# Group norm's reciprocal root: one power on GpSimd in place of a small VectorE sequence, with a new order of steps

### Which function is being tuned?

```python
ret = jnp.einsum('bhst,bhtd->bhsd', scores, v)
mu = jnp.mean(ret, axis=-1, keepdims=True)
var = jnp.var(ret, axis=-1, keepdims=True)
ret = (ret - mu) * jax.lax.rsqrt(var + EPS)      # per token and head, 16 heads of 16
y = jax.nn.silu(h @ wg) * ret @ wo
x = x + y
...
x = x + _L0_ffn_ref(_layernorm(x, axis=-1), ...)          # f2 in the kernel
x = x + _L0_attn_b_ref(_layernorm(x, axis=-1), ...)       # the scan
x = x + _L0_ffn_ref(_layernorm(x, axis=-1), ...)          # f3 in the kernel
```

### Which lines change?

The Newton sequence goes from VectorE; one power with exponent -0.5 on GpSimd takes its place, and the instructions for the sum of squares and EPS stay on VectorE. Every engine's list of steps is in a new order, and the lists are cut at another place (a step now begins where the first layer norm is turned). The depth of the pipeline in chunks stays.

```diff
-        rscr, rvar, rstd = (sb(name, [P, TT * HEADS]) for name in ("rscr", "rvar", "ret_rstd"))
+        rvar, rstd = sb("rvar", [P, TT * HEADS]), sb("ret_rstd", [P, TT * HEADS])
...
-        def dve_group_root(dve, c):
+        def dve_group_var(dve, c):
             dve.wait_ge(ret_squared, c + 1)
-            done = (3 * NEWTON + 2) * c
             nc.vector.tensor_reduce(rvar[:], squares.rearrange("p (h e) -> p h e", e=DH),
                                     AX_X, ALU.add).then_inc(ret_var, 1)
             dve.wait_ge(ret_var, 2 * c + 1)
             nc.vector.tensor_scalar(rvar[:], rvar[:], 1.0 / DH, EPS, ALU.mult, ALU.add).then_inc(ret_var, 1)
-            dve.wait_ge(ret_var, 2 * c + 2)
-
-            nc.vector.tensor_scalar(rstd[:].bitcast(I32), rvar[:].bitcast(I32), 1, None,
-                                    ALU.logical_shift_right).then_inc(ret_root, 1)
-            dve.wait_ge(ret_root, done + 1)
-            nc.vector.tensor_scalar(rstd[:].bitcast(I32), rstd[:].bitcast(I32), -1.0, float(0x5F3759DF), ALU.mult,
-                                    ALU.add).then_inc(ret_root, 1)
-            for step in range(NEWTON):
-                dve.wait_ge(ret_root, done + 3 * step + 2)
-                nc.vector.tensor_tensor(rscr[:], rstd[:], rstd[:], ALU.mult).then_inc(ret_root, 1)
-                dve.wait_ge(ret_root, done + 3 * step + 3)
-                nc.vector.scalar_tensor_tensor(rscr[:], rscr[:], -0.5, rvar[:], ALU.mult,
-                                               ALU.mult).then_inc(ret_root, 1)
-                dve.wait_ge(ret_root, done + 3 * step + 4)
-                nc.vector.scalar_tensor_tensor(rstd[:], rscr[:], 1.5, rstd[:], ALU.add,
-                                               ALU.mult).then_inc(ret_root, 1)
 
         def dve_group_scale(dve, c):
             dve.wait_ge(g_scaled, c + 1)
-            dve.wait_ge(ret_root, (3 * NEWTON + 2) * (c + 1))
+            dve.wait_ge(ret_root, c + 1)
...
+        @per_chunk
+        def pool_group_root(pool, c):
+            pool.wait_ge(ret_var, 2 * (c + 1))
+            after(pool, ret_gated, c)
+            nc.gpsimd.tensor_tensor(rstd[:], rvar[:], const("half")[:, 0:1].to_broadcast([P, TT * HEADS]),
+                                    ALU.pow).then_inc(ret_root, 1)
```

More of the change, by code:

```diff
@@ L1082, in pe_step @@
         def pe_step(pe, i, low):
[L1083 to L1096, removed]
             pe_norm_turn(pe, i, n1)
@@ L1101, in pe_step @@
             pe_collect(pe, i - 3, 7)
+            pe_gate_up(pe, i - 1, f1, 2, True)
+            pe_down(pe, i - 1, f1, 0)
+            pe_gate_up(pe, i - 1, f1, 3, True)
             pe_queries(pe, i)
-            pe_gate_up(pe, i - 1, f1, 2, True)
+            pe_down(pe, i - 1, f1, 1)
+            pe_down(pe, i - 1, f1, 2)
+            pe_gate_up(pe, i - 1, f1, 4, True)
+            pe_norm_turn(pe, i - 3, n5)
             pe_keys(pe, i)
[L1105 to L1109, removed]
             pe_gate_up(pe, i - 1, f1, 5, True)
-            pe_down(pe, i - 1, f1, 2)
             pe_keys_values(pe, i, 0)
+            pe_gate_up(pe, i - 3, f3, 0, low)
             pe_down(pe, i - 1, f1, 3)
-            pe_gate_up(pe, i - 3, f3, 0, low)
             pe_down(pe, i - 1, f1, 4)
+            pe_scan_skip(pe, i - 2)
             pe_gate_up(pe, i - 3, f3, 1, low)
@@ L1118, in pe_step @@
             pe_gate_up(pe, i - 3, f3, 2, low)
-            pe_scan_skip(pe, i - 2)
-            pe_keys_values(pe, i, 1)
+            pe_collect(pe, i - 2, 0)
             pe_gates(pe, i)
             pe_gate_up(pe, i - 3, f3, 3, low)
-            pe_collect(pe, i - 2, 0)
+            pe_keys_values(pe, i, 1)
+            pe_collect(pe, i - 2, 1)
+            pe_gate_up(pe, i - 3, f3, 4, low)
             pe_outer(pe, i)
-            pe_gate_up(pe, i - 3, f3, 4, low)
             pe_scores(pe, i, 0, 0)
@@ L1127, in pe_step @@
             pe_norm_turn(pe, i - 1, n3)
+            pe_gate_up(pe, i - 3, f3, 5, low)
+            pe_scores(pe, i, 0, 1)
             pe_states(pe, i)
-            pe_gate_up(pe, i - 3, f3, 5, low)
-            pe_collect(pe, i - 2, 1)
-            pe_scores(pe, i, 0, 1)
             pe_down(pe, i - 3, f3, 0)
+            pe_down(pe, i - 3, f3, 1)
+            pe_collect(pe, i - 2, 2)
+            pe_down(pe, i - 3, f3, 2)
+            pe_down(pe, i - 3, f3, 3)
             pe_gate_up(pe, i - 1, f2, 0, low)
-            pe_collect(pe, i - 2, 2)
@@ L1135, in pe_step @@
-            pe_down(pe, i - 3, f3, 1)
-            pe_gate_up(pe, i - 1, f2, 1, low)
             pe_values(pe, i, 0)
             pe_scores(pe, i, 1, 0)
-            pe_down(pe, i - 3, f3, 2)
-            pe_gate_up(pe, i - 1, f2, 2, low)
-            pe_down(pe, i - 3, f3, 3)
+            pe_gate_up(pe, i - 1, f2, 1, low)
             pe_collect(pe, i - 2, 3)
             pe_scores(pe, i, 1, 1)
+            pe_gate_up(pe, i - 1, f2, 2, low)
             pe_gate_up(pe, i - 1, f2, 3, low)
             pe_down(pe, i - 3, f3, 4)
-            pe_gate_up(pe, i - 1, f2, 4, low)
@@ L1147, in pe_step @@
             pe_down(pe, i - 3, f3, 5)
             pe_values(pe, i, 1)
+            pe_gate_up(pe, i - 1, f2, 4, low)
+            pe_values_turn(pe, i)
+            pe_down(pe, i - 1, f2, 0)
             pe_gate_up(pe, i - 1, f2, 5, low)
-            pe_values_turn(pe, i)
+            pe_down(pe, i - 1, f2, 1)
+            pe_down(pe, i - 1, f2, 2)
+            pe_down(pe, i - 1, f2, 3)
+            pe_down(pe, i - 1, f2, 4)
+            pe_down(pe, i - 1, f2, 5)
+            pe_collect(pe, i - 2, 4)
@@ L1152, in act_first @@
+            pe_ret_turn(pe, i)
+            pe_collect(pe, i - 2, 5)
+            pe_project(pe, i)
+            pe_norm_turn(pe, i - 1, n4)
+            pe_norm_turn(pe, i, n2)
+            pe_state_inputs(pe, i - 1)
+            pe_collect(pe, i - 2, 6)
         def act_first(act):
@@ L1160, in act_step @@
         def act_step(act, i):
+            act_decay(act, i - 3, 0)
+            act_norm_apply(act, i - 4, n5)
+            act_queries(act, i - 1)
+            act_gate_up(act, i - 2, f1, 3)
+            act_norm_turn(act, i - 4, n5)
+            act_gate_up(act, i - 2, f1, 4)
+            act_decay(act, i - 3, 1)
+            act_gate_up(act, i - 2, f1, 5)
+            act_decay(act, i - 3, 2)
+            act_keys(act, i - 1)
+            act_keys_values(act, i - 1, 0)
+            act_gate_up(act, i - 4, f3, 0)
             act_decay(act, i - 3, 3)
-            act_keys_values(act, i - 1, 0)
             act_gate_up(act, i - 4, f3, 1)
@@ L1165, in act_step @@
             act_gate_up(act, i - 4, f3, 2)
+            act_norm_twice(act, i - 1)
+            act_gate_up(act, i - 4, f3, 3)
+            act_gates(act, i - 1)
             act_keys_values(act, i - 1, 1)
             act_decay(act, i - 3, 5)
-            act_gates(act, i - 1)
-            if i == 1:
-                act_weights(act, 5)
+            act_norm_apply(act, i - 2, n3)
+            act_gate_up(act, i - 4, f3, 4)
+            act_norm_turn(act, i - 2, n3)
+            act_decay(act, i - 3, 6)
+            act_gate_up(act, i - 4, f3, 5)
+            act_decay(act, i - 3, 7)
             if i == 1:
                 act_weights(act, 6)
[L1173 to L1181, removed]
             act_decay(act, i - 3, 8)
             act_gate_up(act, i - 2, f2, 0)
+            act_gate_up(act, i - 2, f2, 1)
             act_decay(act, i - 3, 9)
-            act_gate_up(act, i - 2, f2, 1)
+            act_gate_up(act, i - 2, f2, 2)
             act_decay(act, i - 3, 10)
-            act_gate_up(act, i - 2, f2, 2)
+            act_gate_up(act, i - 2, f2, 3)
+            act_values(act, i - 1)
+            act_group_norm(act, i - 1)
             act_decay(act, i - 3, 11)
-            act_norm_twice(act, i - 1)
-            act_gate_up(act, i - 2, f2, 3)
             act_gate_up(act, i - 2, f2, 4)
+            act_gate_up(act, i - 2, f2, 5)
+            act_ret_turn(act, i - 1)
             act_decay(act, i - 3, 12)
-            act_values(act, i - 1)
-            act_gate_up(act, i - 2, f2, 5)
-            act_group_norm(act, i - 1)
+            act_norm_apply(act, i - 2, n4)
             act_decay(act, i - 3, 13)
-            act_ret_turn(act, i - 1)
-            act_decay(act, i - 3, 14)
-            act_norm_apply(act, i - 2, n4)
             act_norm_turn(act, i - 2, n4)
@@ L1202, in act_step @@
             act_norm_apply(act, i - 1, n2)
-            act_decay(act, i - 3, 15)
+            act_decay(act, i - 3, 14)
             act_norm_turn(act, i - 1, n2)
             act_norm_round(act, i - 1, n2)
+            act_decay(act, i - 3, 15)
             act_norm_apply(act, i, n1)
@@ L1210, in act_step @@
             act_norm_round(act, i, n1)
+            if i == 0:
+                act_weights(act, 5)
             act_gate_up(act, i - 1, f1, 0)
@@ L1213, in act_step @@
             act_steps_exp(act, i - 2)
+            act_gate_up(act, i - 1, f1, 1)
+            if i == 1:
```

(186 more changed lines are left out.)

### Where does the old version spend its time?

The page is one execution under the profiler, slowest core; times in us unless marked ns, Lnnn a source line. Parts: engine busy times, 40 slices in busy tenths (PEclk is TensorE's granted clock), DMA queues, the critical chain, the costliest instruction groups (busy, mean ns, idle before and its releaser), DMA issues.

```text
span 738.6 us, 12077 instructions
## 1 busy us (share of the span) xinstructions
PE 603.6 (82%) x4416; PEld 540.2 (73%) x4416; DVE 549.7 (74%) x1169; ACT 351.1 (48%) x723; POOL 407.5 (55%) x358
## 2 busy tenths in 40 slices
PE   0663988899699989998799979996999788956637
PEld 0542977798588968897689869985998678845526
DVE  4565657499669996899789967997799759846633
ACT  3322312755176437653755456554755355435311
POOL 0111030388466765775668565765677468847940
PEclk9965979899899997999999969999999789976858
DMA  8500000221022122212031203210311131222100
GB/s 317 189 1 0 2 0 1 88 72 59 17 88 72 30 72 88 59 44 72 22 110 58 72 9 109 72 48 10 117 53 44 35 109 59 79 63 96 54 32 16
DMA packets 26925, 46.85 MB, mean 63 GB/s; under 512 B 2800, under 2 KB 9456, under 8 KB 26736
## 3 DMA queue, kind: packets, MB, share of 16 engines
q1 hardware_dynamic: 26864, 46.05, 19.2%
HBM read 43.68 MB, written 2.36 MB: 62 GB/s over the span
## 4 chain that ended last, share of the span: by engine, by line
PE 53%; DVE 23%; ACT 8%; issue 8%; POOL 6%; DMA 2%; SPq 1%; POOLq 0%; DVEq 0%; ACTq 0%
PE bank L304 27%; PE bank L356 10%; DVE hbuf L961 5%; PE bank L522 5%; PE bank L423 4%; PE bank L322 3%; DVE hid L782 2%; DVE n_stats L730 2%; POOL n_rstd L990 2%; PE bank L450 2%; DVE hid L788 1%; ACT gated L758 1%; DVE ret_rstd L902 1%; DMA raw_w<-w_dram 1%; ACT bank L660 1%
## 5 line engine op out<-in xcount | busy, mean ns | idle before, releaser
L961 DVE TENSOR_TENSOR_SCAN hbuf<-bank,hstate,hbuf 128x256 f32<-128x256 f32 x256 | 177.6, 736 | 34.7 <-ACT bank L660 29.1
L1017 POOL TENSOR_TENSOR hbuf<-du,b_rep 128x1024 f32<-128x1024 f32 x64 | 151.6, 2375 | 60.7 <-PE bank L522 43.6
L660 ACT ACTIVATE bank<-delta,a_neg 128x256 f32<-128x256 f32 x256 | 111.8, 470 | 98.3 <-DVE hbuf L961 98.1
L1029 POOL TENSOR_TENSOR hbuf<-hbuf,c_rep 128x1024 f32<-128x1024 f32 x64 | 152.1, 2376 | 5.2
L304 PE MATMUL bank<-in_f_hi,gu_hi 128*128 128x256 f32 x384 | 113.7, 322 | 9.6 <-DVE hid L788 4.8
L990 POOL TENSOR_TENSOR n_rstd<-n_var,cst 128x2 f32<-128x2 f32 (+1 forms) x40 | 30.5, 763 | 134.5 <-DVE n_var L735 100.1
L304 PE MATMUL bank<-in_f_lo,gu_hi 128*128 128x256 f32 x384 | 101.5, 291 | 0.0
L782 DVE SCALAR_TENSOR_TENSOR hid<-hid,bank 128x256 f32<-128x256 f32 x144 | 59.1, 411 | 54.5 <-ACT hid L580 54.0
L356 PE MATMUL bank<-dn_int,hid 128*128 128x256 f32 x384 | 95.2, 389 | 3.3 <-issue 3.3
L304 PEld LDWEIGHTS bank<-in_f_hi,gu_hi 128*128 128x128 f32 x384 | 76.3, 199 | 17.2 <-DVE hid L788 7.2
L522 PE MATMUL bank<-cst,hbuf 128*128 128x128 f32 x512 | 77.9, 303 | 13.3 <-POOL hbuf L1029 13.3
(11 more groups left out here) (161 smaller groups left out, 1325.7 us busy)
## 6 DMA issues: line engine op xcount, KB each, us to landing
c_rep<-bc_dram SPq DMA_DIRECT2D x64, 256.0 KB, 3.4
b_rep<-bc_dram SPq DMA_DIRECT2D x64, 256.0 KB, 3.8
xr<-x_dram SPq DMA_DIRECT2D x8, 256.0 KB, 5.3
out_dram<-xr SPq DMA_DIRECT2D x8, 256.0 KB, 2.2
raw_w<-w_dram SPq DMA_DIRECT2D x2, 768.0 KB, 10.1
raw_gu<-w_gu_dram SPq DMA_DIRECT2D x2, 768.0 KB, 12.0
raw_qkvg<-w_qkvg_dram SPq DMA_DIRECT2D x2, 512.0 KB, 5.9
cst<-consts_dram SPq DMA_DIRECT2D x1, 1024.0 KB, 8.3
```

Of the source, the lines that this page charges most:

```text
L660: nc.scalar.activation(banks[6][:, ft * T:(ft + 1) * T], delta[:, c % 2, ft, :], ACT.Exp, scale=a_neg[:, k:k + 1]).then_inc(decay_made, 1)
L961: nc.vector.tensor_tensor_scan(h, banks[6][:, ft * T:(ft + 1) * T], h, hstate[:, n, ft:ft + 1], ALU.mult, ALU.add).then_inc(scanned, 1)
L1017: nc.gpsimd.tensor_tensor(hbuf[:, g % 3], du[:].unsqueeze(1).to_broadcast([P, 2, FT, T]), b_rep[:, g % RING].unsqueeze(2).to_broadcast([P, ...
L1029: nc.gpsimd.tensor_tensor(h, h, c_rep[:, g % RING].unsqueeze(2).to_broadcast([P, 2, FT, T]), ALU.mult).then_inc(outs_made, 1)
```

### What were the times without the change?

| what | value |
|---|---|
| time, median of 3 runs | 740.38 us (739.88 to 742.38) |
| profiled execution: its time, its span | 740.38 us, 738.6 us |
| TensorE matmul busy | 603.6 us (82%) |
| VectorE busy | 549.7 us (74%), 1169 instructions |
| ScalarE busy | 351.1 us (48%) |
| GpSimd busy | 407.5 us (55%), 358 instructions |
| chain that ended last, by engine | PE 53%, DVE 23%, ACT 8%, issue 8%, POOL 6%, DMA 2%, SPq 1% |

### Did it help?

Slower: a run takes 2.8% more time than it did.

The changed kernel takes 763.87 us (median of four runs, 756.73 to 773.45) where the kernel before takes 740.23: the ratio is 1.0281, with a 95% interval of 1.0205 to 1.0357. The profiled execution took 762.70 us, its span 760.8 us.

What follows compares the result with a forecast made beforehand. The prediction took VectorE's chain from residual add to scaling as the bound in each chunk's group norm. Saving 1.7 us a chunk, 14 us in all, plus some 4 us elsewhere gave 722 us, range 700 to 743 us.

Steps and rivals of the forecast that it cites:

- About 4.6 us a chunk of small instructions lie on the path: Between VectorE's residual add and gating multiply, eleven small instructions fill about 4.6 us a chunk; at most 37 us leaves the path.
- 32 columns take about 5.4 us: The new power on GpSimd, carried on from 701 ns for two columns and 1013 for four: about 5.4 us.
- The stretch from the residual add to the scaling: In each chunk's group norm, about 9.7 us becomes 8.0 with VectorE work run during the power: 14 us less in all.
- Some 4 us more from other places of the new order: Elsewhere, the new order gives TensorE work ahead of a normalization: some 4 us more gain, priced by no row.
- The strongest way to slower: On GpSimd, the power meets a 2.4 us multiply or delays the scan's multiplies: about 750 us; chance of slower 0.17.

### Why was the prediction wrong?

The forecast was 722 us, 18 us faster; measured were 764 us, 24 us slower (22 by the median of 762.70 us, which the differences here go by). The main cause is the power itself: it takes 5.41 us for its 32 columns and lies on the path in every chunk. Cut to 4 columns, 1.0 us, with everything else unchanged, the kernel took 736.86 us, 26 us less. The second cause is the new order's place for the updates of the retention state (two pairs of small VectorE instructions in a chunk): at other places the kernel took 751.90 us, 11 us less. With both edits it took 727.15 us.

These prices are against a root that is nearly free. Against the small instructions the power costs 17 us in the order of before (759.21 us, beside 741.94) but only 4 us in the new order, within the 6 us that the changed kernel's own interval leaves open: with the eleven small instructions put back there the kernel took 759.01 us. The new list sets the gating multiply, two gates and a scan between the root and the scaling, so that a root that is ready early waits: 6.88 us from the variance to the scaling, where the kernel before has 6.19 with a 2.2 us wait in it.

Point by point:

- *About 4.6 us a chunk of small instructions lie on the path, so 37 us is the most that leaves it.* As an upper bound this held, but it was too high: 2.2 us of the 4.6 were a wait behind a GpSimd multiply, which stood in the chunk that was read but not in all eight. Over the span these waits came to 10.6 us (11.0 and 8.8 us for two lines of the Newton steps that take 4.6 us each without them), so that all the small instructions took about 30 us. With the order of before and a 1.0 us power in their place the kernel took 729.06 us against 741.06, 12 us less. The wait is no property of the small instructions: with them gone it showed up in an EPS addition of the next layer norm, which took 2.10 us instead of 0.17.
- *32 columns take about 5.4 us.* Right: 5.41 us, carried on from 701 and 1013 ns for two and four columns.
- *The stretch from the residual add to the scaling goes from 9.7 us to 8.0, since gates, the gating multiply and a scan run during the power: 14 us less.* This is the step that failed. The stretch measured 9.36 us. The terms of the sum came out nearly as forecast (residual add 0.6, gate and up 0.9, variance 1.0 with its hand-overs, power 5.4, hand-over 0.1), but a wait was left out: in the new order the variance waits for ScalarE's squares, which wait for TensorE, 1.34 us in this chunk and 12.5 us over the eight. The sum ran the stretch as if VectorE set its pace. With the wait the path comes into the variance from TensorE, so VectorE's work that was moved from ahead of the variance to behind it saved no time; only the length from the variance on counted. From the variance to the scaling it is 6.50 us with the power and was 6.19 with the small instructions, their wait included.
- *Nothing behind the scaling was counted.* From the scaling to the output projection it is 4.05 us after (363.11 to 367.16) and 3.23 before (349.39 to 352.62). The scan's multiply stands behind the power in GpSimd's queue, and TensorE's list asks for its product ahead of the projection.
- *Some 4 us more from other places of the new order.* The sign was wrong, and no row had priced the term. The two state updates of a chunk were put opposite GpSimd's multiplies and took 46.4 us in all instead of 15.2. The 2.40 us instruction of the kernel before had been read as "as long as one GpSimd multiply", but only as a cost that goes away; the same wait was not counted for the state updates at their new places.
- *The strongest way to slower: the power finds GpSimd in a multiply, or holds back what is queued behind it; 750 us.* The second half happened. The first did not: GpSimd stood idle, 40.0 us in seven waits, when the variance came.

The rows behind the failed step, VectorE's timeline of the changed kernel with the idle time in brackets, then of the kernel before (start us, us, engine, line):

```profile
353.75 0.66 DVE L798 TENSOR_TENSOR xr<-xr,bank 128x512 f32<-128x512 f32 x1
...
356.61 0.69 DVE L883 TENSOR_REDUCE rvar<-probs 128x32 f32<-128x512 f32 x1 [1.34 <-ACT probs L616]
...
363.11 0.69 DVE L893 TENSOR_TENSOR gated<-gated,ret_rstd 128x512 f32<-128x512 f32 x1 [2.01 <-POOL ret_rstd L986]
```

```profile
343.20 0.68 DVE L884 TENSOR_REDUCE rvar<-probs 128x32 f32<-128x512 f32 x1
...
349.39 0.69 DVE L910 TENSOR_TENSOR gated<-gated,ret_rstd 128x512 f32<-128x512 f32 x1
```

The ledger, from medians: 741 us before; with the root nearly free in the old order 729; with the power at its full length there 759; with the small instructions in the new order 759; with the power in the new order, state updates out of GpSimd's way, 752; as written, 763. The new order did cover 7 us of the power (759 to 752); its state updates took back 11.

What stays open: the small instructions, or a shorter exact root, in the new order with the state updates moved were not run, so what the late scaling alone costs there is not shown. The kernels with the 4-column power leave out 28 of 32 roots, so their times are prices and not offers.

### What carries over to other kernels?

A small sequence on a busy engine is not replaced for free by one instruction elsewhere: take its length from the same operation's other shapes (here two and four columns gave 32 within 0.03 us) and set it against the sequence without its waits (2.5 us here), since a wait behind another engine can move on to the next instruction, as it did here. When work is to be hidden under a long instruction, look at what starts the instruction and what starts with its end; putting work under it saves time only where that work had held the stretch up. After a reordering, list the VectorE instructions that read and write SBUF alone, those with two inputs first, and see what GpSimd does at their new places; the EPS addition above has one SBUF input and waited too.

### What did the hardware show unexpectedly?

Two small VectorE instructions in a row can each wait for a GpSimd multiply: in a state update of the changed kernel the first instruction of the pair waits for the multiply in progress, GpSimd's next multiply starts before the second, and 0.61 us become 3.53. The other way round, a GpSimd multiply that began just behind VectorE's scaling took 2.79 us instead of 2.38 (363.22, where the scaling ran from 363.11 for 0.69).

TensorE's granted clock is a further cost, and the larger part of what the long power costs in the chunk read here. Stretches around the end of a state update, first of the changed kernel, then with the power cut to 4 columns (busy us and instructions of each engine, granted clock as a share of full, DMA share, GB/s):

```profile
405.00:416.00 11.00, 9.07 (x77) 7.82 (x75) 10.93 (x18) 5.24 (x12) 8.36 (x7) 0.97 0.19 72
416.00:422.00 6.00, 6.00 (x20) 5.16 (x21) 5.80 (x11) 1.75 (x4) 0.85 (x2) 0.50 0.31 87
```

```profile
395.00:405.70 10.70, 8.77 (x73) 7.52 (x72) 10.63 (x17) 5.24 (x12) 8.35 (x7) 1.00 0.24 74
405.70:411.00 5.30, 5.02 (x29) 4.43 (x29) 5.30 (x10) 1.08 (x3) 0.18 (x1) 1.00 0.35 99
```

After the same idle time (1.93 us) TensorE ran its next 6 us at 0.50, the lower of its two levels (1.2 of 2.4 GHz), in the first and at full clock in the second. The same three groups of matmuls stand in the chain of waits of both, first of the changed kernel:

```profile
415.96 1.22 PE bank L438 x4
417.19 3.51 PE bank L356 x8
420.69 1.65 PE bank L522 x8
```

```profile
405.71 0.71 PE bank L438 x4
...
406.69 1.97 PE bank L356 x8
408.65 0.87 PE bank L522 x8
```

From the end of the update to the next variance it is 21.05 us with the long power and 18.48 with the short one, 2.6 us that the clock accounts for. From one variance to the next this chunk takes 80.35 and 75.30 us: of the 5.05 us between them 1.85 lie from the variance to the projection and 2.6 here. In five chunks of the changed kernel the 6 us behind the update were granted 0.50 three times, 0.74 once and 1.00 once; with the short power 1.00 three times and 0.72 twice. Why the clock fell more often with the long power is not shown. Over the whole span the changed kernel was granted 0.881, the kernel before 0.893 and the one with the short power 0.913.
